# Routed experts in two phases of 24 blocks, and another order of work between the two layers

## The chip, the cores and the metric

The kernel runs on one core of a Trainium2 chip. The metric is the device time of one execution in microseconds (us); the median of three runs of the kernel before is 383.34 us (382.43 to 383.94). The profiled execution took 383.63 us, and its trace spans 381.7 us of it.

## The reference

Two transformer layers over x of 4 batches x 512 tokens x 128 features, all in fp32, with 77 context tokens per batch. Cut to what matters here:

```python
x = x + xattn(_layernorm(x), ctx, ...)     # layer 0: 16 heads of 8, tau and delta on the scores
x = x + ffn(_layernorm(x), U1, V1, b1, U2, V2, b2)   # low rank: 128 -> 32 -> 512, gelu, 512 -> 32 -> 128
x = x + xattn(_layernorm(x), ctx, ...)     # layer 1, other weights
...
# last: mixture of experts over all 2048 tokens, 8 experts, each token goes to its best 2
logits = x_flat @ gate_w.T
probs = softmax(logits); topk_probs, topk_idx = top_k(probs, 2)
hidden = relu(einsum('th,ehf->tef', x_flat, w1) + b1)      # 128 -> 512, for the chosen experts
all_out = einsum('tef,efh->teh', hidden, w2) + b2          # 512 -> 128
y = sum(gathered * topk_probs)
x = x + y
```

## The kernel before, in words

**The attention rounds.** Rounds r = 0 to 3 are the batches of layer 0, rounds 4 to 7 those of layer 1. A round has 16 heads in 8 steps (STEPS) of two heads. In a step TensorE (PE) makes the scores of two heads, ScalarE (ACT) takes their exponential, and PE multiplies by the values ("values"), which land in the PSUM bank nd. Beside this, in the same steps, the next round is prepared: "q" (query product), "qh" and "ql" (its high part by ACT, its low part by VectorE, DVE), and "a", sixteen products whose row maxima DVE takes; "mt" and "mx" turn these maxima and write them out; SyncE (SP) spreads queries and maxima over partitions by DMA. The previous round ends in "evac", "nt", "norm", "bt", "ot", "o" and "resid" (denominators, transposes, output product, residual). ends_at (L61 on) says in which step of the next round ot, o and resid stand.

**The order.** One Python list, SCHEDULE, holds the work of PE, ACT and DVE: BEFORE_0, the rounds of layer 0, BETWEEN, the rounds of layer 1, LATE. Each of the three engines walks through the same list and issues what is its own, in that order, with semaphore waits; an item that waits holds everything behind it on its engine. SP and GpSimd (POOL) have their own hand-written order.

**Between the layers.** The low-rank FFN of layer 0 for batch b is "ftr" (transpose), "fp" (product with U1), "hidden" (four products, then four gelus by ACT), "fq" (product with U2), "fo" (product with V2 and the residual). "stats" and "apply" are the layer norms; n = 8 to 11 belong to layer 1. POOL makes the reciprocal roots of a norm ("norm(n)"). ftr of batch 2 stands in step 7 of round 3, fp of batch 2 right behind "evac" of round 3, before the first "hidden". "stats", 10, "apply", 10, "tr", 6 and "xt", 6 stand behind "mt", 4 and before the last products that precede the scores of round 4.

**Routing.** For each batch b: stats; "tile 0" to "tile 3" (ACT writes the normed rows to xm), "transpose", "logits" (PE, then DVE), "exp" (ACT), "choose" (DVE: rank of each expert, which two are chosen), "count" (PE: tokens before this one with the same expert), "place" (DVE: the row of the sorted array to which each token's copy goes). scatter_rows(b) on POOL writes the rows of a batch to the DRAM array sorted_rows by eight indirect DMAs. The rows of each expert are contiguous and are padded up to whole blocks of 128. After the last place, block_table (DVE) computes for each of 40 blocks (4096 / 128 + 8) its expert and its first row; pad_experts writes 128 padding rows behind each expert's last row, four by SP and four by ACT.

**The blocks.** SP waits for the pads, the rows of all four batches and the table, then load_blocks loads the rows of a block into one of eight slots (UNROLL = 8); block n is loaded when block n - 8 has been weighed. PE: turn_rows(n + 1) (a transpose), first_product(n), second_product(n - 1), each product four fp32 matmuls. DVE: own_weights(n) (copy of the expert's w1), take_up(n + 1) (copy of the turned rows), finish(n - 2) (adds the bias). ACT: relu of four pieces, then weigh(n - 2). POOL: one indirect DMA per block sends the results to DRAM. The 40 blocks are five turns of eight in a hardware loop (Fori; the first and last turns are written out on some engines); each turn reads its experts from a packed word (experts_of, L440). At the end SP waits for all sends, loads the results of the four batches, DVE adds both choices to x, SP stores.

## Time and profile before

| | |
|---|---|
| median of three runs | 383.34 us (382.43 to 383.94) |
| the profiled execution | 383.63 us, span 381.7 us |
| PE, share of the span | 78% (296.6 us) |
| DVE, ACT, POOL | 52%, 49%, 35% |
| mean granted TensorE clock | 0.889 of full |
| layer 0 ends (scores of the last head) | about 100 us |
| first scores of layer 1 | about 164.6 us |
| first product of the first block | 281.4 us |
| last results sent | about 368 us |

All times below are in us from the start of the span. The chain of work that ended last follows each step back to what released it; the timeline lists the instructions in order, with the idle time of the engine before them and its releaser in brackets; the table of windows gives the busy time of each engine and the granted clock (1.00 is 2.4 GHz, 0.50 is 1.2 GHz) in stretches.

### The profile page before, as it was taken

What the parts mean: (1) busy time and instruction counts of PE and PEld (TensorE: products, weight loads), DVE (VectorE), ACT (ScalarE), POOL (GpSimd) and SP (SyncE); (2) the same over time, 40 slices, a digit from 0 to 9 for tenths busy, and PEclk for the clock granted to TensorE, in tenths of its full rate; (3) what the DMA queues carried; (4) which work ended last, traced back from release to release, by engine and by line L of the source; (5) the groups of instructions that cost most, each with busy time, mean ns of one, the idle gap of its engine ahead of it and who ended that gap; (6) DMA issues with size and microseconds to landing.
All of it is one profiled execution on the core that took longest, in us unless ns stands there. A gap on an engine that the chain in (4) does not pass through costs nothing.

```text
span 381.7 us, 6642 instructions
## 1 busy us (share of the span) xinstructions
PE 296.6 (78%) x1678; PEld 192.4 (50%) x1679; DVE 199.1 (52%) x677; ACT 187.6 (49%) x446; POOL 134.9 (35%) x181
## 2 busy tenths in 40 slices
PE   7877788988757768488888985845959999999930
PEld 3444244533324335253444442533459998899920
DVE  7676454846425355354646376457324455555515
ACT  7114676676473150237666873320016676677730
POOL 5662520214205010504001117767603544545540
PEclk9999999999997785559999998675969999999985
DMA  7422110139000210102100001101321222222117
GB/s 245 139 83 86 51 58 31 51 99 445 37 0 2 86 45 10 36 1 88 61 29 1 5 3 59 39 33 62 117 56 52 63 75 66 73 66 67 44 54 310
DMA packets 17847, 27.95 MB, mean 73 GB/s; under 512 B 3809, under 2 KB 11018, under 8 KB 17546
## 3 DMA queue, kind: packets, MB, share of 16 engines
q1 hardware_dynamic: 14906, 21.82, 16.7%
q0 software_dynamic: 2352, 5.14, 3.9%
q10 hardware_dynamic: 560, 0.65, 0.6%
q8 instruction: 12, 0.20, 0.2%
q14 instruction: 17, 0.14, 0.1%
HBM read 13.77 MB, written 7.21 MB: 55 GB/s over the span
## 4 chain that ended last, share of the span: by engine, by line
PE 56%; DVE 17%; POOL 8%; issue 7%; ACT 7%; DMA 3%; SPq 0%; DVEq 0%; ACTq 0%; POOLq 0%
PE mring L1201 10%; PE sc L1209 10%; PE nd L1153 6%; PE sc L1140 6%; PE mring L1129 6%; DVE maxima L890 5%; POOL sorted_rows L600 4%; PE ring L1118 3%; PE ring L1248 2%; DVE xn L850 2%; PE sc L1227 2%; PE ring L1162 2%; ACT probs L702 2%; DVE ln_stats L838 2%; PE ring L1194 1%
## 5 line engine op out<-in xcount | busy, mean ns | idle before, releaser
L702 ACT ACTIVATE probs<-sc 77x512 f32<-77x512 f32 x128 | 68.5, 590 | 37.0 <-PE sc L1140 36.7
L890 DVE TENSOR_REDUCE maxima<-mring 128x4 f32<-128x308 f32 x128 | 56.3, 474 | 44.9 <-PE mring L1129 42.3
L804 ACT ACTIVATE probs<-mring,e_b 128x128 f32<-128x128 f32 x160 | 45.8, 368 | 49.8 <-PE mring L1201 49.7
L688 POOL DMA_INDIRECT results<-probs,goes_to x40 | 39.9, 998 | 53.7 <-ACT probs L794 53.1
L1129 PE MATMUL mring<-ka,qs 128*128 128x308 f32 x128 | 44.9, 407 | 12.0 <-DVE maxima L890 10.5
L606 POOL TENSOR_SCALAR ln_var<-ln_mv 128x4 f32<-128x4 f32 x16 | 3.9, 241 | 141.1 <-DVE ln_mv L841 140.8
L1140 PE MATMUL sc<-qs,ka 128*77 128x512 f32 x128 | 48.7, 456 | 3.6 <-ACT probs L702 3.6
L1209 PE MATMUL sc<-w,probs 128*128 x320 | 44.7, 284 | 0.7 <-ACT probs L804 0.7
L1201 PE MATMUL mring<-xs,hid 128*128 128x128 f32 x320 | 44.5, 284 | 0.4 <-DVE hid L1059 0.4
L1129 PEld LDWEIGHTS mring<-ka,qs 128*128 128x128 f32 x128 | 26.3, 211 | 36.1 <-DVE maxima L890 22.2
L1201 PEld LDWEIGHTS mring<-xs,hid 128*128 128x128 f32 x320 | 40.5, 199 | 1.3 <-DVE hid L1059 0.7
L1209 PEld LDWEIGHTS sc<-w,probs 128*128 128x128 f32 x320 | 39.5, 194 | 1.5 <-issue 1.1
L600 POOL DMA_INDIRECT sorted_rows<-hid,slots x32 | 31.4, 980 | 21.1 <-DVE slots L1015 12.5
L1153 PE MATMUL nd<-probs,vm 128*32 128x512 f32 x256 | 35.0, 618 | 3.3 <-ACT nds L728 1.6
L1054 DVE COPY xs<-ring 128x128 f32<-128x128 f32 x40 | 11.6, 291 | 44.1 <-PE ring L1194 44.0
L1227 PE MATMUL sc<-zeros 128*128 128x512 f32 x58 | 30.7, 675 | 1.4 <-DVE zeros L1079 1.4
L1140 PEld LDWEIGHTS sc<-qs,ka 128*77 128x77 f32 x128 | 17.4, 151 | 21.6 <-ACT probs L702 16.9
L1059 DVE COPY hid<-w 128x512 f32 x40 | 17.4, 435 | 4.4 <-PE mring L1201 2.2
L1227 PEld LDWEIGHTS sc<-zeros 128*128 128x128 f32 x58 | 12.1, 220 | 14.3 <-issue 13.1
L1118 PE MATMUL ring<-ident,xn 128*128 128x128 f32 x48 | 8.0, 292 | 13.1 <-DVE xn L850 6.7
L794 ACT ACTIVATE probs<-probs,hid 128x128 f32<-128x128 f32 x40 | 16.6, 415 | 1.6 <-DVE probs L1065 1.5
L1194 PE MATMUL ring<-ident,hid 128*128 128x128 f32 x40 | 11.5, 287 | 5.4 <-DMA hid<-sorted_rows 3.5
(140 smaller groups left out, 404.3 us busy)
## 6 DMA issues: line engine op xcount, KB each, us to landing
qs<-qh SPq DMA_DIRECT2D x16, 256.0 KB, 2.4
w<-in_w SPq DMA_DIRECT2D x2, 2048.0 KB
hid<-sorted_rows SPq DMA_DIRECT2D x40, 72.0 KB, 1.8
qs<-ql SPq DMA_DIRECT2D x8, 256.0 KB, 2.4
probs<-results SPq DMA_DIRECT2D x4, 512.0 KB, 4.8
x<-in_x SPq DMA_DIRECT2D x4, 256.0 KB, 4.1
out<-x SPq DMA_DIRECT2D x4, 256.0 KB, 2.3
results<-probs,goes_to POOLq DMA_INDIRECT x40, 2.3
```

The source lines that it names most:

```text
L600: pool.indirect_dma_start(out=sorted_rows, out_offset=bass.IndirectOffsetOnAxis(ap=to, axis=0), in_=xm[:, b % 2, t], in_offset=None).then_ ...
L688: pool.indirect_dma_start(out=results, out_offset=bass.IndirectOffsetOnAxis(ap=goes_to[:, u:u + 1], axis=0), in_=ys[:, u], in_offset=None) ...
L702: nc.scalar.activation(probs[0:CTX, g % PROB_SLOTS], sc[0:CTX, g % SC_BANKS], ACT.Exp).then_inc(exp_done, 1)
L804: ins = nc.scalar.activation(ht[:, u % 2, i], mring[:, u % 2, 128 * i:128 * i + 128], ACT.Relu, bias=e_b1[:, bass.ds(e[u] * FF_BLOCKS + i, ...
L890: drains(nc.vector.tensor_reduce(maxima[:, r % 2, t, c::GROUPS], src, AX.X, ALU.max), "a", r, i)
L1118: ins = nc.tensor.transpose(bank(*u)[:, 128 * t:128 * t + 128], src[:, t], ident[:])
L1129: fills(nc.tensor.matmul(bank("a", r, i)[:, 0:PER_GROUP * CTX], qs[:, r % Q_SLOTS, c, 128 * t:128 * t + 128], ka[:, r % KA_SLOTS, c], star ...
L1140: nc.tensor.matmul(sc[0:CTX, g % SC_BANKS], ka[:, r % KA_SLOTS, c, CTX * j:CTX * j + CTX], qs[:, r % Q_SLOTS, c], start=True, stop=True).t ...
L1153: ins = nc.tensor.matmul(nd[32 * j:32 * j + 32], vm[:, b, c, j], probs[:, (HEADS * r + PER_GROUP * c + j) % PROB_SLOTS], start=(c % 2 == 0 ...
L1201: ins = nc.tensor.matmul(mring[:, u % 2, 128 * i:128 * i + 128], w1_own[:, u % 2, 128 * i:128 * i + 128], xs[:, u % 2], start=True, stop=True)
L1209: ins = nc.tensor.matmul(sc[:, u % 2, 0:DIM], ht[:, u % 2, i], w2[:, bass.ds(e * FF + i * DIM, DIM)], start=(i == 0), stop=(i == FF_BLOCKS ...
L1227: nc.tensor.matmul(sc[:, 0], zeros[:, 0:128], zeros[:], start=True, stop=True)
```

## The change

It does four things.

- **Two phases.** Batches 0 and 1 are sorted, padded and given a table of 24 blocks (2048 / 128 + 8) of their own (phase 0), batches 2 and 3 another (phase 1): 48 blocks in place of 40. block_table and pad_experts are called once per phase. Routing of batches 0 and 1 is moved earlier within rounds 6 and 7.
- **Blocks in the schedule.** Loops are gone; each block is an item of SCHEDULE. Blocks 0 to 8 stand between the steps of the routing of batch 3, table 1 between blocks 8 and 9. Blocks wait for the table, the pads and the rows of their own phase only. The turned rows land in sc bank 2 and nd, no longer in ring. The 14 warm-up products before the blocks become 6 before the first rows.
- **Results in two parts.** The results of batches 0 and 1 are loaded after block 35 has been loaded and added to x after blocks 39 and 42; batches 2 and 3 follow after the last block.
- **The order between the layers** and ends_at: see the diff.

The core of the diff (renamed tiles, constants of the arrays and the removed loops are left out):

```diff
-          (3, 4): [("fp", 1)], (3, 5): [("v", 1, 2)], (3, 6): [("stats", 6)], (3, 7): [("apply", 6), ("ftr", 2)],
+          (3, 4): [("fp", 1)], (3, 5): [("v", 1, 2)], (3, 6): [("stats", 6)], (3, 7): [("apply", 6)],
...
-ROUTE_AT = {(6, 0): [("stats", 0)], (6, 1): [("tile 0", 0)], (6, 2): [("tile 1", 0)], (6, 3): [("tile 2", 0)],
-            (6, 4): [("tile 3", 0)], (6, 7): [("transpose", 0)],
-            (7, 0): [("stats", 1), ("logits", 0)], (7, 1): [("exp", 0), ("choose", 0), ("tile 0", 1)],
-            (7, 2): [("tile 1", 1)], (7, 3): [("tile 2", 1), ("count", 0)], (7, 4): [("tile 3", 1), ("place", 0)],
-            (7, 5): [("transpose", 1)], (7, 6): [("logits", 1), ("stats", 2)], (7, 7): [("exp", 1), ("choose", 1), ("count", 1)]}
-ON_VECTOR = (0, 1, 2, 4, 5, 6, 7, 8, 9)
-WARM_BEFORE, WARM_MOE = 4, 14
+ROUTE_AT = {(6, 0): [("stats", 0)], (6, 1): [("tile 0", 0), ("tile 1", 0)], (6, 2): [("tile 2", 0)],
+            (6, 3): [("tile 3", 0)], (6, 4): [("transpose", 0)], (6, 5): [("logits", 0)], (6, 6): [("exp", 0), ("choose", 0)],
+            (6, 7): [("stats", 1), ("count", 0), ("place", 0)],
+            (7, 0): [("tile 0", 1)], (7, 1): [("tile 1", 1), ("tile 2", 1)], (7, 2): [("tile 3", 1)], (7, 3): [("transpose", 1)],
+            (7, 4): [("logits", 1)], (7, 5): [("exp", 1), ("choose", 1)], (7, 6): [("count", 1), ("stats", 2)],
+            (7, 7): [("place", 1)]}
+ON_VECTOR = (0, 1, 2, 4, 5, 6, 7, 8, 9, 10)
+WARM_BEFORE = 4
...
-BETWEEN = [("values", 3, 3), ("evac", 3, 1), ("fp", 2), ("hidden", 0), ("nt", 3, 1), ("norm", 3, 1), ("bt", 3), ("fq", 0), ("hidden", 1),
-           ("ot", 3), ("o", 3), ("resid", 3), ("fo", 0), ("stats", 8), ("stats", 7), ("fq", 1), ("hidden", 2), ("apply", 8),
-           ("tr", 4), ("xt", 4), ("q", 4), ("qh", 4), ("ql", 4), ("fo", 1), ("apply", 7), ("ftr", 3), ("fp", 3), ("stats", 9),
-           ("fq", 2), ("hidden", 3), ("apply", 9), ("fo", 2), ("tr", 5), ("xt", 5), ("q", 5), ("qh", 5), *tiles_of(4, range(4)),
-           ("fq", 3), *tiles_of(4, range(4, 8)), ("fo", 3), *tiles_of(4, range(8, 16)), ("exp table",), ("mt", 4), ("mx", 4),
-           ("ql", 5), ("stats", 10), ("apply", 10), ("tr", 6), ("xt", 6), ("v", 1, 3), *tiles_of(5, range(6))]
-
+BETWEEN = [("values", 3, 3), ("evac", 3, 1), ("hidden", 0), ("nt", 3, 1), ("norm", 3, 1), ("ftr", 2), ("bt", 3), ("ot", 3),
+           ("fp", 2), ("hidden", 1), ("fq", 0), ("o", 3), ("resid", 3), ("fo", 0), ("stats", 8), ("stats", 7), ("hidden", 2),
+           ("fq", 1), ("apply", 8), ("tr", 4), ("xt", 4), ("q", 4), ("qh", 4), ("fo", 1), ("apply", 7), ("ql", 4), ("ftr", 3),
+           ("stats", 9), ("fp", 3), ("fq", 2), ("hidden", 3), ("apply", 9), ("fo", 2), ("tr", 5), ("xt", 5), ("q", 5), ("qh", 5),
+           *tiles_of(4, range(4)), ("stats", 10), ("fq", 3), *tiles_of(4, range(4, 8)), ("fo", 3), ("exp table",),
+           *tiles_of(4, range(8, 12)), ("ql", 5), *tiles_of(4, range(12, 16)), ("apply", 10), ("mt", 4), ("mx", 4),
+           ("tr", 6), ("xt", 6), ("v", 1, 3), *tiles_of(5, range(6))]
 
...
-    return (4, 5, 5) if r % BATCH == BATCH - 1 else (5, 6, 7)
+    return (4, 5, 5) if r % BATCH >= BATCH - 2 else (5, 6, 7)
...
-LATE = [("values", LAST, 3), ("evac", LAST, 1), ("route", "place", 1), *(("route", "tile %d" % t, B2) for t in range(TILES)),
-        ("nt", LAST, 1), ("norm", LAST, 1), ("bt", LAST), ("ot", LAST), ("route", "transpose", B2), ("o", LAST), ("resid", LAST),
-        ("route", "stats", B3), ("route", "logits", B2), ("route", "exp", B2), ("warm", 2), ("route", "choose", B2),
-        ("route", "count", B2), ("route", "place", B2), *(("route", "tile %d" % t, B3) for t in range(TILES)),
-        ("route", "transpose", B3), ("route", "logits", B3), ("route", "exp", B3),
-        ("route", "choose", B3), ("route", "count", B3), ("route", "place", B3)]
+PHASES, RESULTS_AT = 2, 36
+
+
+def blocks(*which):
+    return [("block", n) for n in which]
+
+
+LATE = [("values", LAST, 3), ("evac", LAST, 1), *(("route", "tile %d" % t, B2) for t in range(TILES)),
+        ("nt", LAST, 1), ("norm", LAST, 1), ("bt", LAST), ("ot", LAST), ("table", 0), ("route", "transpose", B2),
+        ("o", LAST), ("resid", LAST), ("route", "stats", B3), ("pads",), ("route", "logits", B2), ("route", "exp", B2),
+        ("route", "choose", B2), ("route", "count", B2), ("warm", 6), ("first rows",), ("route", "place", B2), *blocks(0),
+        *(("route", "tile %d" % t, B3) for t in range(TILES)), *blocks(1), ("route", "transpose", B3), *blocks(2),
+        ("route", "logits", B3), *blocks(3), ("route", "exp", B3), *blocks(4), ("route", "choose", B3), *blocks(5),
+        ("route", "count", B3), *blocks(6), ("route", "place", B3), *blocks(7, 8), ("table", 1), *blocks(*range(9, 40)),
+        ("combine", 0), *blocks(40, 41, 42), ("combine", 1), *blocks(*range(43, 48)), ("last blocks",),
+        ("combine", 2), ("combine", 3)]
...
+PHASE_BLOCKS = TOKENS * TOPK // PHASES // 128 + EXPERTS
+BLOCKS = PHASES * PHASE_BLOCKS
+SPARE = EXPERTS
+PHASE_ROWS = EXPERTS * REGION + SPARE * 128
+PHASE_TILES = TOKEN_TILES // PHASES
...
+        def pad_experts(eng, phase, experts):
+
+            eng.wait_ge(pads_known, phase + 1)
             for e in experts:
-                at_row = eng.value_load(pad_at[0:1, e:e + 1], min_val=0, max_val=(EXPERTS - 1) * REGION + TOKENS)
-                eng.dma_start(sorted_rows[bass.ds(at_row, 128), :], io["pad_rows"][128 * e:128 * e + 128]).then_inc(pads_sent, 16)
+                at_row = eng.value_load(pad_at[0:1, phase, e:e + 1], min_val=0, max_val=PHASES * PHASE_ROWS - 128)
+                eng.dma_start(sorted_rows[bass.ds(at_row, 128), :],
+                              io["pad_rows"][phase, 128 * e:128 * e + 128]).then_inc(pads_sent[phase], 16)
+
+        def xbank(n):
+
+            return nd if n % 2 else sc[:, SC_BANKS - 1]
+
+        experts = {}
+
+        def experts_at(eng, n):
+
+            if n % PHASE_BLOCKS == 0:
+                eng.wait_ge(table_done, n // PHASE_BLOCKS + 1)
+            if n % UNROLL == 0:
+                experts[eng] = experts_of(eng, n // UNROLL)
+            return experts[eng]
...
+            def load_block(n):
+                u, phase = n % UNROLL, n // PHASE_BLOCKS
+                if n % PHASE_BLOCKS == 0:
+                    sp.wait_ge(pads_sent[phase], 16 * (EXPERTS + 1))
+                    for b in (2 * phase, 2 * phase + 1):
+                        sp.wait_ge(rows_sent[b], 16 * TILES * TOPK)
+                    sp.wait_ge(table_done, phase + 1)
+                first = sp.value_load(blk_row[0:1, n:n + 1], min_val=0, max_val=PHASES * PHASE_ROWS - 128)
+                wait(sp, ys_weighed, n - UNROLL + 1)
+                sp.dma_start(rows[:, u], sorted_rows[bass.ds(first, 128), :]).then_inc(rows_in[u], 16)
+
+            def load_results(b):
+                src = results[2 * SEQ * b:2 * SEQ * (b + 1), :].rearrange("(p m) d -> p (m d)", p=128)
+                sp.dma_start(yt[b], src).then_inc(yt_in[b], 16)
+
+            def store(b):
+                sp.wait_ge(x_final, b + 1)
+                sp.dma_start(out[b], x[:, b]).then_inc(x_out, 16)
+
+            pad_experts(sp, 0, range(0, EXPERTS, 2))
+            for n in range(PHASE_BLOCKS):
+                load_block(n)
+            pad_experts(sp, 1, range(EXPERTS))
+            for n in range(PHASE_BLOCKS, RESULTS_AT):
+                load_block(n)
+            for u in range(UNROLL):
+                sp.wait_ge(ys_sent[u], 16 * TURNS // PHASES)
+            load_results(0)
+            load_results(1)
+            for n in range(RESULTS_AT, BLOCKS):
+                load_block(n)
+            store(0)
+            store(1)
             for u in range(UNROLL):
                 sp.wait_ge(ys_sent[u], 16 * TURNS)
+            load_results(2)
+            load_results(3)
+            store(2)
+            store(3)
...
+            norm(3 * BATCH)
+            norm(3 * BATCH + 1)
+            scatter_rows(0)
+            norm(3 * BATCH + 2)
+            scatter_rows(1)
+            norm(3 * BATCH + 3)
+            scatter_rows(2)
+            for n in range(7):
+                send_results(n)
+            scatter_rows(3)
+            for n in range(7, BLOCKS):
...
+            def block_at(n):
+                u, e = n % UNROLL, experts_at(dve, n)
+                own_weights(n, u, e[u])
+                if n + 1 < BLOCKS:
+                    take_up(n + 1, (u + 1) % UNROLL)
+                if n >= 2:
+                    finish(n - 2, (u - 2) % UNROLL, e[u - 2], (n - 2) // UNROLL)
...
+            def block_at(n):
+                u = n % UNROLL
+                if n + 1 < BLOCKS:
+                    turn_rows(n + 1, (u + 1) % UNROLL, (n + 1) // UNROLL)
+                first_product(n, u)
+                e = experts_at(pe, n)
+                if n:
+                    second_product(n - 1, (u - 1) % UNROLL, e[u - 1])
...
+                elif kind == "first rows":
+                    pe.wait_ge(exp_done, HEADS * ROUNDS)
+                    pe.wait_ge(nd_copied, 2 * ROUNDS)
+                    turn_rows(0, 0, 0)
+                elif kind == "block":
+                    block_at(*which)
+                elif kind == "last blocks":
+                    second_product(BLOCKS - 1, UNROLL - 1, experts[pe][UNROLL - 1])
...
```

## Rows read from the trace of the kernel before

**Rows 1.** The page, part 2: granted TensorE clock in tenths, forty slices of 9.5 us.
```profile
PEclk9999999999997785559999998675969999999985
```
**Rows 2.** Table of windows: stretch, its length, busy time of each engine, granted clock, DMA.
```profile
232.70:236.70 4.00, 0.00 (x0) 0.00 (x0) 3.69 (x14) 0.00 (x0) 3.09 (x4) 0.83 0.16 55
...
281.40:285.40 4.00, 4.00 (x18) 4.00 (x19) 1.17 (x4) 1.14 (x4) 0.00 (x0) 0.50 0.28 69
```
**Rows 3.** The chain that ended last, between the layers: start, length, what.
```profile
101.50 1.12 DVE xn L850 x4
...
107.32 2.43 ACT hid L767 x4
...
117.67 0.87 DVE ln_stats L838 x4
...
154.91 0.78 DVE ln_stats L838 x4
...
160.13 1.11 PE ring L1118 x4
...
164.78 0.85 PE sc L1140 x2
```
**Rows 4.** Timeline of the routing after the last round: start, length, engine, line.
```profile
236.71 0.64 PE L1187 MATMUL ring<-chosen,before 128*128 128x32 f32 x2 [4.04 <-DVE chosen L995]
...
239.71 0.60 ACT L728 ACTIVATE nds<-nd 128x512 f32<-128x512 f32 x1 [7.65 <-PE nd L1153]
...
246.14 0.69 DVE L871 TENSOR_TENSOR x<-ring,xb 128x512 f32<-128x512 f32 x1 [3.81 <-PE ring L1162]
...
251.85 0.41 PE L1187 MATMUL ring<-chosen,before 128*128 128x32 f32 x2 [3.20 <-DVE chosen L995]
...
262.77 13.88 PE L1227 MATMUL sc<-zeros 128*128 128x512 f32 x28
263.00 0.77 DVE L1008 TENSOR_TENSOR offset<-ring,offset 128x8 f32<-128x8 f32 x4 [0.93 <-PE ring L1188]
...
264.99 0.15 DVE L1023 CAST pad_at<-offset 1x8 int32<-1x8 f32 x1
...
270.68 0.17 DVE L1049 CAST blk_row<-blk_f 1x40 int32<-1x40 f32 x1
```
**Rows 5.** The chain that ended last, from the last scatter to the first block.
```profile
265.36 1.00 POOL sorted_rows L600
...
274.32 2.27 DMA sorted_rows<-hid,slots
...
279.43 0.32 PE ring L1194
...
281.38 2.07 PE mring L1201 x8
```
**Rows 6.** The same chain within the blocks: first products of one turn and the next.
```profile
318.20 0.89 PE mring L1201 x8
...
329.89 0.89 PE mring L1201 x8
...
332.65 1.15 PE mring L1201 x8
```
**Rows 7.** Lines L463, L462 (pads) and L552 (block load, window 320 to 322) on SP: ns min/median/max.
```profile
L463 SPq DMA_DIRECT2D sorted_rows<-in_pad_rows x4: 467/543/662, 266.2 to 270.3; - x4
...
L462 SPq TENSOR_LOAD <-pad_at x4: 272/332/494, 265.2 to 269.5; - x4
...
L552 SPq DMA_DIRECT2D hid<-sorted_rows x1: 333/333/333, 321.0 to 321.0; - x1
```
**Rows 8.** Line L1054 (take_up): idle time of DVE before it, us and times.
```profile
  PE ring L1194: 44.0, 38
```
**Rows 9.** Timeline of the end: the first and the last of DVE's eight additions.
```profile
373.76 0.69 DVE L1110 TENSOR_TENSOR x<-x,probs 128x512 f32<-128x512 f32 x1 [6.78 <-DMA probs<-results]
...
378.54 0.69 DVE L1112 TENSOR_TENSOR x<-x,probs 128x512 f32<-128x512 f32 x1
```

219 lines of the change are left out of this document (87 added, 132 removed).

## The prediction

> **What bounds the kernel now.** I first read the clock and the table of windows, to see which stretches are slow. TensorE runs at 2.4 GHz in the rounds and in the blocks, and at 1.2 GHz over much of two stretches: between the layers and in the routing [rows 1]. Then I followed the chain that ended last. Between the layers it is a relay of small steps over all engines: norm statistics, gelus, transposes [rows 3]. In the routing it hops between DVE and a waiting PE [rows 4], and then hangs on POOL alone: eight indirect DMAs from 265.36, the last landed at 274.32 + 2.27, the first block's rows turned at 279.43, its first product at 281.38 [rows 5]. From there PE bounds everything: first products follow each other in (329.89 - 318.20) / 6 = 1.95 us, and 2.76 us where one turn of eight ends and the next begins [rows 6]. The last 8 us are loads, additions and stores [rows 9]. So the change has three things to gain, the two relays and part of the tail, and one sure price: eight more blocks on the bounding engine.
>
> **Between the layers.** Before, ftr of batch 2 waits for the norm applied at 101.50, and values and fp stand behind it; the first gelus start at 107.32 [rows 3]. Now hidden 0 needs neither. The last exponentials of round 3 end at about 100, values, evac and a table load take 3.8 us more, so gelus can start near 103.8: 3.5 us earlier. fo 0 moves ahead likewise; I put stats 8 (117.67 before [rows 3]) at 113.3. Statistics of norm 9 go in front of fp 3 on DVE, which takes about 1.7 us more from the wait for tr 5. DVE gets 1.2 us of stats 10 inside the products "a" of round 4: -5.5 us by the end of them. Then, before, stats 10 starts at 154.91, POOL's roots and ACT's apply follow, and tr 6 comes at 160.13 [rows 3]; now stats 10 is done earlier, the apply is on DVE (1.1 us), and tr 6 follows mt 4 at once: about 4 us. The scores of round 4, at 164.78 before [rows 3], then come 9.5 us earlier. Bounds: -6 (a ring bank or a late "ql" takes a part) and -12 (the denser order also lifts the clock for part of the stretch). ends_at for rounds 2 and 6 moves the same instructions by a step beside ACT's exponentials: nothing, or 0.5 us either way.
>
> **Rounds 6 and 7.** Routing of batch 1 before left PE idle for 4.04 us at its count [rows 4], with no exponential left to hide it. Now count follows choose by one step for both batches; a choose takes DVE 3.2 us (the wait at 251.85 [rows 4]), of which a step covers about half. Two stalls of 1.5 us inside the rounds, less one of 0.6 that goes: the last exponentials end 2.4 us later (not counting the shift above), but evac, at 239.71 before [rows 4], comes right after values, at 235.5.
>
> **Up to the first block.** From evac to the count of batch 2 was 251.85 - 239.71 = 12.1 us [rows 4]. Table 0 now sits on DVE within it. The table of 40 blocks took 270.68 + 0.17 - 264.99 = 5.9 us [rows 4]; with 24 its four widest operations shrink, I take 5.3. DVE was idle 3.81 us there [rows 4], so it adds 1.5, and PE at 2.4 GHz gives some back: count 2 at 248.9. Six warm-up products are 12 of the 28 instructions that took 13.88 us, the slow ones first [rows 4]: 6.9 us. The first rows are turned at about 256.7. Those rows are not late: place 1 is done near 234.2, a scatter takes 276.6 - 265.36 = 11.2 us and 2.8 more to a turned block [rows 5], so 248.5. DVE then places batch 2 (264.99 - 263.00 = 2.0 us [rows 4]) in front of block 0, and from turned rows to first product it was 281.38 - 279.43 = 1.95 us [rows 5]. First product: 260.7 in place of 281.4, **-20.7 us**, bounds -17 and -25 by the two clocks of the warm-up and the two stalls. POOL's scatter 2 and the held-back first sends are covered: eight slots of results give it until block 8 is finished; likewise scatter 3 behind send 6 (sends 1.3 us each against 1.95 per block, so the queue catches up). If that cover went, a block would wait for a send, 2 to 3 us. ACT's four pads stand behind table 0 and end before logits 2.
>
> **The blocks.** Eight more: 8 x 1.95 = **+15.6**. The loops go: a turn's end cost 2.76 - 1.95 = 0.8 us [rows 6], four times 3.2; reading the experts' word stays, PE's behind first_product: **-2.1**, between 0 and -3.2. The Trainium skill, "Runtime: NRT & Kernel Launch", section "Instruction fetch mechanics", says that fetching runs ahead only in sequence and that a taken branch can stall for it; by that rule straight code would give all 3.2 back, 1.1 us below my sum.
>
> **Routing of batch 3 between blocks 0 and 9.** DVE waits for take_up 44.0 / 38 = 1.16 us per block [rows 8]; that is all its room. choose 3 (3.2) stops PE for 2.5, place (2.0) for 1.3, logits for 0.9 because own_weights(3) is queued behind it, and table 1 (5.3) for 4.6. PE's own transposes, logits and count take 2.3. Sum 11.6; 1.0 for a half clock in parts of it: **+12.6** (9 to 19). After table 1 PE has been idle as long as in 232.70:236.70, where the clock fell; at 281.40:285.40 it took 4 us of full work at half speed to get it back [rows 2]: **+2**.
>
> **Pads of phase 1 on SP.** This is the step that I trust most. SP issues load 23 and then all eight pads of phase 1 before it may load block 24. 318.20 is block 17's first product [rows 6]; the load at 321.0 is block 23's [rows 7], 2.8 us after it. Pads follow each other in (270.3 - 266.2) / 3 = 1.38 us [rows 7] (a read of the row number, register work, 0.54 us of issue). From load 23: 1.1 to the first pad, 7 x 1.38 = 9.7, 0.5 for its issue, 2 for landing, 0.9 to load 24, 1.9 for its rows: 16.1, so 18.9 after block 17's first product. turn_rows(24) stands in front of first_product(23) and is due 6 x 1.95 - 0.1 = 11.6 after it: **+7.3**, and another clock restart, **+2**. Bounds: 3.5 (0.9 us a pad, close to a block load's rhythm, without ACT issuing beside it) and 9.
> The Trainium skill, "DMA: Bandwidth & Descriptors", section "Latency and other measured facts", puts the floor of a tensor_load at about 600 ns; here its median is 332 ns [rows 7], so the row decides; by the page's figure eight of them would make the stall 2.1 us longer.
>
> **Combine and the tail.** Each of combine 0 and 1 puts 1.4 us on DVE against 1.16 of room [rows 8]: +0.8 for both. The early loads and stores are covered by the 4.9 us by which a block's load leads its use; without that cover they would cost 2 to 4. At the end two batches are left instead of four: (378.54 + 0.69 - 373.76) / 2 = **-2.7** [rows 9].
>
> **Sum** against the profiled 383.63 (0.3 above the median): -9.5 - 20.7 + 15.6 - 2.1 + 12.6 + 2 + 7.3 + 2 + 0.8 - 2.7 = +5.3, thus 388.9 us.
>
> **Rivals.**
> - *The clock stays up* (faster). The denser order between the layers keeps PE at 2.4 GHz there, and stalls of 4.6 and 7.3 us don't lower it. For it: the clock was still 0.83 over four idle us [rows 2]. Against it: it fell right after. Price: about 6.5 us between the layers (11 pairs of "a" by 0.24, slow fq, fo, q, scores), both restarts and the 1.0: -11.5, 377.4. It decides for a gain once it gives more than 7.2 us. 0.17.
> - *The pads are hidden* or nearly: SP issues them faster alone, and no restart follows. -3.8 to -9.3: 380 to 385, say 383. 0.15.
> - *PE stays at 1.2 GHz through blocks 0 to 9*, because routing breaks the work up. For it: the clock fell in the routing before [rows 1]. At half clock a block takes 3.8 us and PE, not DVE, bounds: +7, 396. 0.15.
> - *The early phase isn't early*: counts of batches 0 and 1 stall PE by 4.04 each [rows 4] and place 1 slips: first block only 14 us earlier, 395.5. 0.05.
>
> **Chances.** Forecast as summed, with its own bounds 384 to 394: 0.48. Range 379.5 to 396.5: it takes in the hidden pads and the slow blocks, and cuts off most of the clock rival. 0.5% is 1.9 us, about what a measurement can tell from no change. Faster: the clock rival and a part of the pads: 0.21. Same: the rest of the pads and the low end of my own range: 0.14. Slower: 0.65.
>
> **What would show it.** Scores of round 4 near 155; the first block's product near 251 (260.7 less 9.5); a gap on PE of some 4.6 us behind block 8 with DVE in the table; a gap of some 7 us in front of block 23's first product that ends with SP's load of block 24; 1.2 GHz after both; about 1.95 us per block elsewhere; DVE's last additions over in half the time. The forecast fails if SP's pads cost under 1 us each, or if the stretch between the layers gives much more or less than 9.5.

## The result, and the profile of the changed kernel

The changed kernel takes **399.02 us** (median of 4 runs, 396.56 to 402.43) beside 382.88 us of the kernel before (380.06 to 383.94) on the same chip: a ratio of 1.044, with a 95% interval of 1.034 to 1.054. It is slower, as forecast, but by 16 us where the sum had 5, and it lies outside the range given. The profiled execution took 399.45 us (span 397.6), and its account is made against that one. Now and then an execution of a kernel is some per cent slower at a lower clock, and the medians and ratios here are taken without those.

The page of the changed kernel: span, busy time, granted clock.
```profile
span 397.6 us, 7106 instructions
PE 305.7 (77%) x1794; PEld 205.2 (52%) x1794; DVE 210.5 (53%) x736; ACT 196.3 (49%) x481; POOL 142.6 (36%) x187
PEclk9998999999997866999998976689879997999995
```
Forty slices of 9.9 us. Against [rows 1], the slow stretch between the layers (slices 13 to 16) is shorter. New are a dip in round 7 (slice 22), the two that were forecast, behind the second block table (29, 30) and in front of block 24 (34), and a small one in the first rounds (slice 4), to which I come at the end.

Divided at the points that both traces have (starts of exponentials and of first products, us from the start of the span), the 10.6 us between forecast and profile lie here:

| stretch | before | after | change | forecast |
|---|---|---|---|---|
| start to the end of round 3 | 99.4 | 102.7 | +3.3 | 0 |
| to the first exponential of round 4 | 65.8 | 52.2 | -13.6 | -9.5 |
| rounds 4 and 5 | 35.5 | 35.1 | -0.4 | 0 |
| rounds 6 and 7, to the last exponential | 30.7 | 40.0 | **+9.3** | +2.4 |
| to the first block's first product | 50.0 | 31.4 | -18.6 | -23.1 |
| to the end of the span | 100.3 | 136.2 | +35.9 | +35.5 |

The table of windows, the two rounds with the routing of batches 0 and 1: the kernel before, and then the changed one (stretch, length, busy time and instructions of PE, PEld, DVE, ACT and POOL, granted clock, DMA).
```profile
200.70:217.20 16.50, 14.33 (x87) 7.13 (x85) 8.83 (x32) 12.31 (x26) 2.29 (x6) 1.00 0.01 2
217.20:231.40 14.20, 12.68 (x86) 7.29 (x90) 8.15 (x34) 11.39 (x26) 4.33 (x7) 1.00 0.04 12
```
```profile
190.00:211.60 21.60, 16.17 (x99) 9.06 (x99) 12.48 (x48) 12.45 (x27) 1.78 (x5) 0.98 0.01 3
211.60:230.00 18.40, 13.73 (x79) 6.88 (x81) 8.30 (x36) 11.36 (x25) 10.19 (x14) 0.87 0.09 33
```
Before, PE is busy for 87 and 89% of these two rounds and ACT for 75 and 80%: there is little room. After, ACT has the same work (12.45 and 11.36 us) spread over 9.3 us more. PE's busy time grows by 2.9 us (29.90 for 27.01), at a granted clock of 0.98 and 0.87 where both rounds had 1.00; the other 6.4 us are idle time of PE. Where the engines wait stands in the timeline of the end of both rounds in the changed kernel (start, length, engine, line, tile; in brackets the idle time before it and what ended it).
```profile
202.98 1.16 PE L1218 MATMUL ring<-wo,ot 128*128 128x128 f32 x8
203.97 0.96 PE L1233 MATMUL ring<-gate,xtm 128*128 128x8 f32 x8
...
204.97 0.19 DVE L1035 TENSOR_REDUCE lmax<-ring 128x4 f32<-128x32 f32 x1
205.25 1.08 ACT L756 ACTIVATE probs<-sc 77x512 f32<-77x512 f32 x2 [2.01 <-PE sc L1196]
...
206.96 0.19 DVE L1042 TENSOR_REDUCE rsum<-expl 128x4 f32<-128x32 f32 x1 [1.58 <-ACT expl L850]
...
210.18 0.19 DVE L1061 TENSOR_TENSOR hid<-second_at,chosen 128x32 f32<-128x32 f32 x1
210.25 0.38 PE L1243 MATMUL ring<-chosen,before 128*128 128x32 f32 x2 [2.22 <-issue]
...
210.84 2.08 PE L1196 MATMUL sc<-qs,ka 128*77 128x512 f32 x4
...
211.57 1.07 ACT L756 ACTIVATE probs<-sc 77x512 f32<-77x512 f32 x2 [3.67 <-PE sc L1196]
...
227.89 0.64 PE L1243 MATMUL ring<-chosen,before 128*128 128x32 f32 x2 [3.47 <-DVE chosen L1058]
...
229.49 1.07 ACT L756 ACTIVATE probs<-sc 77x512 f32<-77x512 f32 x2 [3.70 <-PE sc L1196]
```
The choice of batch 0 is a run of DVE operations, each of which needs the one before, from 206.96 on, and the count can start at 210.25. The count stands one step behind it in PE's order, ahead of the next scores. So PE waits 2.22 us, the scores come late, and ACT waits 3.67 us for them. In round 7 the same happens with 3.47 and 3.70. The logits (L1233) hold scores without a wait of PE: output product and logits stand one behind the other ahead of the scores, PE is busy with them, and ACT waits 2.01 us at 205.25.

From the last exponential to the first block, to be held against [rows 4, 5]; the timeline of the changed kernel:
```profile
234.68 0.60 ACT L782 ACTIVATE nds<-nd 128x512 f32<-128x512 f32 x1 [4.11 <-PE nd L1209]
...
242.25 0.17 DVE L1114 CAST blk_row<-blk_f 1x24 int32<-1x24 f32 x1
...
248.04 0.63 PE L1243 MATMUL ring<-chosen,before 128*128 128x32 f32 x2 [7.77 <-DVE chosen L1058]
...
248.91 8.36 PE L1281 MATMUL sc<-zeros 128*128 128x512 f32 x12
...
261.36 1.77 PE L1257 MATMUL mring<-xs,hid 128*128 128x128 f32 x8 [3.86 <-DVE hid L1124]
```
Evac to the count of batch 2 takes 13.4 us, as forecast. But evac starts 4.7 us behind the last exponential and not 1.7, since PE is late there and the products ahead of it run at half clock after the stall at 227.89 (values take 1.94 and 1.88 us where they take 1.06 at full clock), and the twelve warm-up products take 8.4 us and not 6.9.

The blocks: first products that waited, then SP's queue, PE at block 24 and the clock around both stops.
```profile
270.77 1.16 PE L1257 MATMUL mring<-xs,hid 128*128 128x128 f32 x8 [0.89 <-DVE hid L1124]
...
277.75 1.16 PE L1257 MATMUL mring<-xs,hid 128*128 128x128 f32 x8 [2.67 <-DVE hid L1124]
...
284.75 1.16 PE L1257 MATMUL mring<-xs,hid 128*128 128x128 f32 x8 [0.92 <-DVE hid L1124]
...
293.47 2.07 PE L1257 MATMUL mring<-xs,hid 128*128 128x128 f32 x8 [4.56 <-DVE hid L1124]
```
```profile
312.73 2.47 SPq L583 DMA_DIRECT2D hid<-sorted_rows  x2
...
315.98 9.57 SPq L477 DMA_DIRECT2D sorted_rows<-in_pad_rows  x8
328.20 16.46 SPq L583 DMA_DIRECT2D hid<-sorted_rows  x11
```
```profile
330.10 0.48 PE L1250 MATMUL sc<-ident,hid 128*128 128x128 f32 x1 [6.38 <-DMA hid<-sorted_rows]
```
```profile
287.00:291.00 4.00, 1.91 (x17) 1.65 (x15) 3.59 (x18) 2.03 (x8) 2.04 (x3) 1.00 0.18 53
291.00:295.00 4.00, 1.53 (x7) 1.53 (x8) 2.82 (x15) 0.00 (x0) 3.08 (x4) 0.68 0.15 53
...
326.00:330.00 4.00, 0.00 (x0) 0.00 (x0) 0.00 (x0) 0.00 (x0) 0.00 (x0) 0.57 0.19 53
330.00:334.00 4.00, 3.90 (x21) 3.91 (x22) 1.11 (x5) 1.43 (x5) 0.00 (x0) 0.57 0.29 70
334.00:338.00 4.00, 4.00 (x38) 4.00 (x38) 2.49 (x10) 2.50 (x10) 2.12 (x2) 1.00 0.22 58
```
These are the gaps that the forecast named, in their places. The choice takes 2.67 us out of PE (2.5 forecast), the second table 4.56 (4.6). Eight pads leave SP from 315.98 on, 9.57 us from the first to the end of the last, load 24 follows at 328.20, and PE has waited 6.38 us for it; from 326 to 330 none of the five engines is busy.

### The profile page after: what moved, and what is told of

Its sections match the earlier page's. It is cut to its first block, busy times and chain, and to the rows that moved or that the text cites. A ratio compares the mean times of both kernels' runs of the same rounds, so it can differ in the third digit from the quotient of the medians.

```text
span 397.6 us, 7106 instructions
## 1 busy us (share of the span) xinstructions
PE 305.7 (77%) x1794; PEld 205.2 (52%) x1794; DVE 210.5 (53%) x736; ACT 196.3 (49%) x481; POOL 142.6 (36%) x187
## 4 chain that ended last, share of the span: by engine, by line
PE 54%; DVE 21%; ACT 7%; issue 7%; DMA 4%; POOL 3%; SPq 2%; DVEq 1%; ACTq 0%; POOLq 0%
PE mring L1257 10%; PE sc L1265 8%; PE nd L1209 7%; PE sc L1196 5%; PE mring L1185 5%; DVE maxima L942 5%; PE sc L1281 2%; PE ring L1174 2%; PE ring L1310 2%; DVE xn L902 2%; ACT probs L756 2%; PE ring L1218 2%; DVE ln_stats L890 2%; PE ring L1325 2%; PE ring L1362 1%
## 5 line engine op out<-in xcount | busy, mean ns | idle before, releaser
L862 ACT ACTIVATE probs<-mring,e_b 128x128 f32<-128x128 f32 x192 | 54.9, 368 | 68.3 <-PE mring L1257 67.2
L729 POOL DMA_INDIRECT results<-probs,goes_to x48 | 48.0, 1001 | 58.7 <-ACT probs L854 56.9
L1257 PE MATMUL mring<-xs,hid 128*128 128x128 f32 x384 | 56.1, 293 | 13.9 <-DVE hid L1124 13.9
L1257 PEld LDWEIGHTS mring<-xs,hid 128*128 128x128 f32 x384 | 51.1, 207 | 15.6 <-DVE hid L1124 15.6
L1265 PE MATMUL sc<-w,probs 128*128 x384 | 55.5, 290 | 0.7 <-ACT probs L862 0.7
L1265 PEld LDWEIGHTS sc<-w,probs 128*128 128x128 f32 x384 | 49.2, 201 | 2.5 <-issue 1.6
L648 POOL DMA_INDIRECT sorted_rows<-hid,slots x32 | 31.4, 980 | 25.7 <-DVE slots L1078 16.9
L1281 PE MATMUL sc<-zeros 128*128 128x512 f32 x38 | 22.7, 743 | 1.5 <-DVE zeros L1152 1.5
L1119 DVE COPY xs<-nd 128x128 f32<-128x128 f32 x24 | 7.0, 291 | 26.0 <-PE nd L1250 26.0
L640 POOL CAST ka<-ks 32x308 fp32r<-32x308 f32 x28 | 12.6, 451 | 7.2 <-PE sc L1196 4.1
L682 POOL TENSOR_TENSOR xb<-x,wide 128x512 f32<-128x512 f32 x12 | 15.1, 1267 | 0.1
```

Of the source, the lines that this page charges most:

```text
L648: pool.indirect_dma_start(out=sorted_rows, out_offset=bass.IndirectOffsetOnAxis(ap=to, axis=0), in_=xm[:, b % 2, t], in_offset=None).then_ ...
L729: pool.indirect_dma_start(out=results, out_offset=bass.IndirectOffsetOnAxis(ap=goes_to[:, u:u + 1], axis=0), in_=ys[:, u], in_offset=None) ...
L862: ins = nc.scalar.activation(ht[:, u % 2, i], mring[:, u % 2, 128 * i:128 * i + 128], ACT.Relu, bias=e_b1[:, bass.ds(e[u] * FF_BLOCKS + i, ...
L1257: ins = nc.tensor.matmul(mring[:, u % 2, 128 * i:128 * i + 128], w1_own[:, u % 2, 128 * i:128 * i + 128], xs[:, u % 2], start=True, stop=True)
L1265: ins = nc.tensor.matmul(sc[:, u % 2, 0:DIM], ht[:, u % 2, i], w2[:, bass.ds(e * FF + i * DIM, DIM)], start=(i == 0), stop=(i == FF_BLOCKS ...
L1281: nc.tensor.matmul(sc[:, 0], zeros[:, 0:128], zeros[:], start=True, stop=True)
```

## The experiments

Ratios are against runs of the kernel before on the same chip as each experiment, with 95% intervals; "rounds" are lengths between first exponentials, and the last one ends at the last exponential. There is one trace of each kernel.

**The old division of exponentials.** Back to the old ends_at in the changed kernel, for rounds 2 and 6.
```diff
-    return (4, 5, 5) if r % BATCH >= BATCH - 2 else (5, 6, 7)
+    return (4, 5, 5) if r % BATCH == BATCH - 1 else (5, 6, 7)
```


> The changed kernel with one edit undone: ends_at gives (4, 5, 5) again for the last batch of a layer only, so the residual of rounds 1 and 5 stands in step 7 and not in step 5. Theory A (the early residual holds what is queued behind it on DVE): in round 2 it delayed the apply of norm 4 and with it PE, 1.6 us; in round 7 it delayed choose of batch 1 by 1.8 us, and the wait of PE at its count falls from 3.47 to about 1.7 us. Together 3 to 5 us, time about 395. Theory B (these delays are the clock's chance and not the order's): no change, 399.

398.23 us, ratio 1.040 (1.030 to 1.050): no measurable difference from the changed kernel, B's side of the two. But round 2 lasts 17.2 us and not 18.9, so the new division costs 1.7 us there, where I had priced "nothing, or 0.5". The row behind it is in the changed kernel's round 2: the residual on DVE now stands a step earlier, ahead of the apply of norm 4, and the transposes of norm 4 stand in PE's order ahead of scores, and wait.
```profile
84.20 0.66 PE L1174 MATMUL ring<-ident,xn 128*128 128x128 f32 x4 [1.41 <-DVE xn L902]
```
Every kernel here with the new division has a round 2 of 18.9 us, every one without it 17.2 or 17.3. Round 6 takes that gain back: 23.0 us, not 21.6. That isn't the division: among the kernels with the early routing of the changed kernel, the early routing alone (old division) has 21.6 and the pads spread (new division) 23.1. What differs is the clock. Where the round lasts 23 us its granted clock is 0.88 or 0.89 and PE is busy for 17.7 to 18.0 us; where it lasts 21.6, they are 0.97 or 0.98 and 16.0 to 16.2. Theory A had one more sign, PE's wait at the count of batch 1 falling to 1.7 us; it stays at 3.47.

**The pads spread.** SP sends one pad of the second phase behind each of the loads 16 to 23.
```diff
             for n in range(PHASE_BLOCKS):
                 load_block(n)
-            pad_experts(sp, 1, range(EXPERTS))
+                if n >= PHASE_BLOCKS - EXPERTS:
+                    pad_experts(sp, 1, [n - (PHASE_BLOCKS - EXPERTS)])
```


> The changed kernel, with the eight pads of phase 1 issued by SP one behind each of the loads of blocks 16 to 23 and not all behind load 23. Theory A (SP's queue is what block 24 waits for): the gap of 6.4 us in front of block 23's first product goes, and with it the blocks at 1.2 GHz behind it, 1.7 us; time 390 to 392. Theory B (block 24 would wait anyway, for the rows of batch 3 or for the pads to land): less than 3 us, 396 or more.

391.5 us, the median of only two executions (390.03 and 393.06), ratio 1.022 (1.009 to 1.035): theory A by the time, with an interval that also reaches to B. The trace is of an execution of 398.21 us, so only SP's pace and the blocks are read from it. In it the wait in front of block 24 shrinks but doesn't go. The intervals from one take-up of rows on DVE to the next are 4.39 and 3.41 us there, against 8.75 and 3.31 in the changed kernel: 4.3 us less. PE's row, and SP's last pad and the loads behind it:
```profile
328.98 0.33 PE L1251 MATMUL sc<-ident,hid 128*128 128x128 f32 x1 [2.17 <-DMA hid<-sorted_rows]
```
```profile
322.97 0.54 SPq L477 DMA_DIRECT2D sorted_rows<-in_pad_rows  x1
325.82 4.82 SPq L583 DMA_DIRECT2D hid<-sorted_rows  x5
```
In this kernel SP issues a load and a pad in some 2.5 us (loads at 306.71, 309.17, 311.69), against 1.95 us for a block, so it falls behind over the eight. From the last pad to load 24 it is 2.85 us, 1.5 more than between the pads and loads before it: load 24 also waits for the last pad to land, which was a part of theory B.

**The new order between the layers alone**, in the kernel before: its BETWEEN list, apply 10 on DVE, ftr 2 out of round 3; one phase of 40 blocks, old routing, old ends_at.
```diff
-          (3, 4): [("fp", 1)], ... (3, 7): [("apply", 6), ("ftr", 2)],
+          (3, 4): [("fp", 1)], ... (3, 7): [("apply", 6)],
-ON_VECTOR = (0, 1, 2, 4, 5, 6, 7, 8, 9)
+ON_VECTOR = (0, 1, 2, 4, 5, 6, 7, 8, 9, 10)
```


> The kernel before, with only the new order between the layers (BETWEEN, ftr of batch 2 out of round 3, apply of norm 10 on DVE); ends_at, routing, table and loops as before. Theory A (the two parts add up; the traces show 13.6 us less from the end of round 3 to the first exponential of round 4): 369 to 370. Theory B (part of that gain needs the rest of the change, or is given back in the routing): 373 or more, as the forecast's 9.5.

**372.63 us, ratio 0.973 (0.964 to 0.982).** The part between the layers works, and better than I had it. The windows of that stretch: in the kernel before, here, and in the changed kernel.
```profile
99.40:165.20 65.80, 43.50 (x174) 23.32 (x167) 28.66 (x89) 21.83 (x37) 15.24 (x23) 0.73 0.08 26
```
```profile
102.60:154.20 51.60, 37.00 (x174) 20.38 (x167) 29.54 (x93) 19.90 (x33) 14.85 (x21) 0.88 0.09 33
```
```profile
102.70:154.90 52.20, 38.06 (x174) 20.82 (x167) 29.34 (x93) 19.84 (x33) 14.84 (x21) 0.84 0.09 33
```
PE does the same 174 instructions in 37.0 us of busy time in place of 43.5, at a granted clock of 0.88 in place of 0.73. So of the 14.2 us up to 6.5 are the clock, the price that it had in the rival where the clock stays up, and the rest are relays that are shorter. (In the changed kernel it is up to 5.4 of 13.6 us.) The time lies between A and B: in the profiled run the first rounds took 3.2 us more than before, in code that this change touches in one step only (see the last section), which took a part of the gain back.

**The two phases alone**: the changed kernel with the old order between the layers and the old ends_at.
```diff
-BETWEEN = [("values", 3, 3), ("evac", 3, 1), ("hidden", 0), ("nt", 3, 1), ("norm", 3, 1), ("ftr", 2), ...
+BETWEEN = [("values", 3, 3), ("evac", 3, 1), ("fp", 2), ("hidden", 0), ("nt", 3, 1), ("norm", 3, 1), ...
```

> The changed kernel with the old order between the layers and the old ends_at: the two phases, the early routing and the blocks in the schedule alone. Theory A (the parts add up): 399 + 13.6 less the 3 to 5 of ends_at, 408 to 410. Theory B (the phases alone are about as good as before, and what is lost comes from how both orders meet): under 400.

406.4 us, ratio 1.063 (1.050 to 1.076), a little under the 408 to 410 of theory A. The two halves of the change pull in opposite directions, and add up: 381.1 (before, in these runs) - 8.5 for the one and + 25.3 for the other gives 397.9, and both together measured 398.2 with the same ends_at.

**The counts one step later**, in the changed kernel, with the place of batch 1 behind the rounds.
```diff
-            (6, 7): [("stats", 1), ("count", 0), ("place", 0)],
-            (7, 0): [("tile 0", 1)], ...
-            (7, 6): [("count", 1), ("stats", 2)], (7, 7): [("place", 1)]}
+            (6, 7): [("stats", 1)],
+            (7, 0): [("count", 0), ("place", 0), ("tile 0", 1)], ...
+            (7, 6): [("stats", 2)], (7, 7): [("count", 1)]}
```


> The changed kernel with the count of batch 0 moved from step (6, 7) to (7, 0), together with its place, the count of batch 1 from (7, 6) to (7, 7), and the place of batch 1 to the head of the work after the rounds. Nothing is left out. Theory A (the products of the count stand in TensorE's order before DVE has chosen, and hold the scores behind them): the idle stretches of 2.2 us and 3.5 us in front of the two counts go, rounds 6 and 7 together last 33 to 36 us and not 40.0, and with up to 1 us for the place of batch 1 the time is 393 to 396 us. Theory B (DVE itself is late in these rounds, because the choice costs it more than there is room for, wherever the count stands): the two rounds stay at 38 us or more together, the time at 397.5 us or more.

396.36 us, ratio 1.035 (1.028 to 1.041), and rounds 6 and 7 last 39.6 us together: theory B by the rounds, between the two by the time. PE's waits ahead of the counts did shrink, from 2.22 and 3.47 us to 1.59 and 0.30, but another took their place. ACT, start of round 7:
```profile
211.54 1.08 ACT L756 ACTIVATE probs<-sc 77x512 f32<-77x512 f32 x2 [0.56 <-PE sc L1196]
...
216.59 0.49 ACT L841 ACTIVATE hid<-x,ln_shift,ln_rstd 128x128 f32<-128x128 f32 x1 [3.98 <-POOL ln_shift L673]
```
The statistics of batch 1 stand behind the choice in DVE's order, POOL's roots come after them, and the tile of batch 1 waits for those on ACT, ahead of the exponentials. My story of the count alone was too small: the early routing put choice, statistics, count, place and tile into three successive steps, and whichever is moved, the next is late.

**The routing of batches 0 and 1 in its old steps**, in the kernel with the old ends_at. All of the two phases stays.
```diff
-            (6, 3): [("tile 3", 0)], (6, 4): [("transpose", 0)], (6, 5): [("logits", 0)], (6, 6): [("exp", 0), ("choose", 0)],
+            (6, 4): [("tile 3", 0)], (6, 7): [("transpose", 0)],
+            (7, 0): [("stats", 1), ("logits", 0)], (7, 1): [("exp", 0), ("choose", 0), ("tile 0", 1)],
...
```

> The kernel of the experiment with the old division of exponentials, with the routing of batches 0 and 1 in rounds 6 and 7 also put back to the steps that it had in the kernel before (the place of batch 1 at the head of the work after the rounds). All else of the two phases stands. Theory A (the early routing costs about 9 us in rounds 6 and 7): round 6 falls from 23.0 to 16.5 to 17.5 us, round 7 from 18.3 to about 14.5 us, some 1 to 2 us come back between the last round and the first block because the place of batch 1 lies there, and the time is 388.5 to 391.5 us, against 398.2 us. Theory B (the rounds are longer for another reason in the new program, such as where its instructions lie): the rounds stay at 38 us or more together and the time at 396 us or more.

392.81 us, ratio 1.026 (1.020 to 1.032), 5.4 us less than with the early routing. Its windows:
```profile
190.40:207.00 16.60, 14.41 (x88) 7.15 (x86) 8.91 (x32) 12.36 (x26) 2.30 (x6) 1.00 0.01 2
207.00:221.20 14.20, 12.69 (x86) 7.29 (x90) 8.18 (x34) 11.40 (x26) 4.34 (x7) 1.00 0.03 12
221.20:256.00 34.80, 18.43 (x71) 10.51 (x63) 19.80 (x93) 4.20 (x11) 17.19 (x22) 0.70 0.20 64
```
The rounds are back at 30.8 us (41.3 with the early routing and this ends_at), which is theory A in full. The time missed A's 391.5 by 1.3 us because more comes back behind the rounds than I allowed: 34.8 us up to the first product where the changed kernel has 31.4. The wait of 4.04 us for the choice of batch 1 [rows 4] is there again, with its length unchanged.

**The early routing alone**, added to the kernel with the new order between the layers; one phase.
```diff
-            (7, 0): [("stats", 1), ("logits", 0)], (7, 1): [("exp", 0), ("choose", 0), ("tile 0", 1)],
+            (6, 5): [("logits", 0)], (6, 6): [("exp", 0), ("choose", 0)], (6, 7): [("stats", 1), ("count", 0), ("place", 0)],
...
```

> The kernel before with the new order between the layers (372.6 us), and with the new steps of the routing of batches 0 and 1 alone added; one phase of 40 blocks as before. Theory A (the early routing costs by itself, whatever comes after the rounds): rounds 6 and 7 last 21 to 23 and about 18 us in place of 16.5 and 14.2, 8 to 10 us more, of which the stretch behind them gives back 1 to 2 us since the place of batch 1 is gone from it: 379 to 381.5 us. Theory B (the cost comes only with the two phases): 371 to 374 us.

379.93 us, ratio 0.996 (0.992 to 0.999), 7.3 us more than the 372.63 without it: theory A. Rounds 6 and 7 last 21.6 and 19.1 us. The cost belongs to the early routing and needs no second phase; in one phase it buys nothing.

**Loops written out** in the kernel with the new order between the layers.
```diff
-            with pe.Fori(1, TURNS - 1) as turn:
-                moe_blocks(turn)
+            for turn in range(1, TURNS - 1):
+                moe_blocks(turn)
```


> The kernel before with the new order between the layers (372.6 us), and with the hardware loops over the blocks of experts written out on SP, ACT, DVE and PE. Theory A (the end of a turn costs what my forecast took for it, 2.1 us in all): 370 to 371.3 us, and the first interval of each turn is as long as the others. Theory B (straight code costs the fetch of its instructions instead, and the turns give nothing): 372 us or more.

**370.26 us, ratio 0.967 (0.959 to 0.975): the fastest kernel of this study**, 3.3% under the kernel before. Of the loops 2.4 us came off (2.1 forecast), with intervals that overlap. In the traces the intervals between take-ups at the ends of the four turns fall from 2.54, 3.08, 2.73 and 2.36 us to 2.1 to 2.2 us, 2.0 us in all. About 0.2 us stays at each turn, so the Trainium skill's rule ("Runtime: NRT & Kernel Launch", section "Instruction fetch mechanics"), by which all 3.2 us would come back, gives somewhat more than the trace shows; reading the experts' word stays in the turn in both kernels.

**The routing of batch 3 in pieces**, in the changed kernel. DVE's choice goes in three pieces, the places in two, the table in eight, one before each block up to 18; POOL sends two more results ahead of scatter 3.
```diff
-        ... ("route", "choose", B3), *blocks(5),
-        ("route", "count", B3), *blocks(6), ("route", "place", B3), *blocks(7, 8), ("table", 1), *blocks(*range(9, 40)),
+        ("route", "choose a", B3), *blocks(5), ("route", "choose b", B3), *blocks(6), ("route", "choose c", B3), *blocks(7),
+        ("route", "count", B3), *blocks(8), ("route", "place a", B3), *blocks(9), ("route", "place b", B3), *blocks(10),
+        *(i for n in range(11, 19) for i in (("table part", 1), ("block", n))), *blocks(*range(19, 40)),
```


> The changed kernel with the work of DVE for the routing of batch 3 cut into smaller pieces: the choice in three pieces ahead of blocks 5, 6 and 7, the places in two ahead of blocks 9 and 10, the second block table in pieces ahead of blocks 11 to 18; POOL sends the results of blocks 0 to 8 ahead of the scatter of batch 3. Theory A (a block has room on DVE for a small piece, and only the long pieces let TensorE wait and its clock fall): the stretch from the first block's product to that of block 10 keeps its 36 us or loses up to 4 us, the clock stays up from block 4 on, and the time is 6 to 9 us less, 390 to 393 us. Theory B (the routing costs what its operations last on DVE, in small pieces as in long ones, because a block has no room): 397 us or more.

391.00 us, ratio 1.020 (1.013 to 1.027): 8.0 us less, theory A. DVE's operations are the same, so what was paid is not what they last but the idle time that a long run of them leaves on PE, and the half clock behind it. (POOL's order changed in the same edit, and its share was not tried by itself.) In the trace no block from 5 to 18 takes over 2.75 us from one take-up to the next, while the changed kernel has 4.65, 4.0, 6.39 and 4.16 us among them.

**All mends together**: old ends_at, old routing steps for batches 0 and 1, pieces, pads behind loads 16 to 23. The diffs are the four above, on one kernel.

> All mends together: the changed kernel with the old division of exponentials, the routing of batches 0 and 1 in the steps of the kernel before, the routing of batch 3 in pieces, and the pads of the second phase sent one behind each of the loads 16 to 23. Theory A (the costs that the experiments named add up): from 392.8 us, 4 us less for the pads and 6 to 9 us less for the routing: 380 to 383 us, which is still 8 us or more above the kernel with the new order between the layers alone, because eight more blocks of 1.95 us stay. Theory B (the pieces run into the pads, or give nothing): 386 us or more. If two phases were worth it once mended, it would come out at 372 us or less.

376.26 us, ratio 0.984 (0.978 to 0.991): 4 us better than theory A. Its clock, and the stretch of blocks from the first product to 312:
```profile
PEclk9999959999999699599999996678999999999995
```
```profile
254.20:312.00 57.80, 54.43 (x435) 51.11 (x436) 33.83 (x144) 36.89 (x129) 35.90 (x37) 0.97 0.28 84
```
Both clock restarts are gone, and PE is busy for 54.4 of 57.8 us. The surplus lies at the pads: by the two intervals at block 24 their spreading alone took 4.3 us off, here it is 8.0 (2.15 and 1.90 us for 8.75 and 3.31). The likely reason, not tried by itself: the pieces stretch blocks 9 to 16 to 2.0 to 2.4 us, close to SP's 2.5 us for a load and a pad, and the wait at block 24 is gone: its interval is 2.15 us.

**The pads behind loads 13 to 20** instead, else the same.
```diff
-                if n >= PHASE_BLOCKS - EXPERTS:
-                    pad_experts(sp, 1, [n - (PHASE_BLOCKS - EXPERTS)])
+                if 13 <= n < 21:
+                    pad_experts(sp, 1, [n - 13])
```

> As the kernel with all mends, but the pads stand behind the loads 13 to 20, so that three loads without a pad are left in which SP can catch up before the second phase begins. Theory A (SP needs 2.5 us for a load and a pad, against 1.95 us for a block, and was late for the second phase): TensorE's wait ahead of block 24 falls to under 1 us, 1 to 3 us less than the kernel with the pads behind 16 to 23. Theory B (the wait ahead of block 24 is for the pads' landing or for the rows' scatter): within 1 us of it.

376.05 us, ratio 0.982 (0.975 to 0.988): the same. There was no wait left to remove, so this run can't tell the two theories apart.

**The early routing with room**, in the kernel with all mends: each count stands two steps behind its choice and not one. The main lines:
```diff
+            (6, 6): [("exp", 0), ("choose", 0)],
+            (7, 0): [("stats", 1), ("count", 0)], (7, 1): [("place", 0), ("tile 0", 1)],
+            (7, 5): [("exp", 1), ("choose", 1)], (7, 6): [("stats", 2)], (7, 7): [("count", 1)]}
...
```


> The kernel with all mends (376.3 us, pads behind 16 to 23), but with the routing of batches 0 and 1 early again, spaced so that two steps lie between each choice and its count: batch 0 up to its choice in step (6, 6) as in the changed kernel, its count in (7, 0) and its place in (7, 1); batch 1 one step behind that, its choice in (7, 5), its count in (7, 7), its place at the head of the work after the rounds; nothing of the routing in step (6, 7). Theory A (what the early routing cost is the distance of one step between the choice on DVE, 3.3 us of operations that depend on one another, and the count on TensorE, not its being early): rounds 6 and 7 together last 31 to 33 us, the wait ahead of the count of batch 1 behind the rounds (4.0 us) is gone, and the time is 372 to 375 us. Theory B (it costs at any distance, because a step leaves no room for it on one of the engines): 35 us or more for the two rounds, and 377 us or more.

378.10 us, ratio 0.987 (0.981 to 0.992), and 36.4 us for rounds 6 and 7: theory B. Waits that the spacing leaves, at the logits of batch 0, at its count and at the tile of batch 1:
```profile
204.86 1.03 PE L1253 MATMUL ring<-gate,xtm 128*128 128x8 f32 x8 [0.77 <-ACT ot L791]
```
```profile
211.21 0.38 PE L1263 MATMUL ring<-chosen,before 128*128 128x32 f32 x2 [1.60 <-issue]
```
```profile
215.22 0.49 ACT L844 ACTIVATE hid<-x,ln_shift,ln_rstd 128x128 f32<-128x128 f32 x1 [2.03 <-POOL ln_shift L676]
```
The room takes off 4 to 5 us of the two rounds (40.7 or 41.3 to 36.4), 5.6 us over the old steps remain. A part of them is PE's own busy time, 28.5 us where the kernel before has 27.0, at a granted clock of 0.91 in round 7. Which of the waits makes up the rest was not tried by itself.

## Why the prediction was wrong, step by step

- **Rounds 6 and 7: this step failed.** It read "two stalls of 1.5 us inside the rounds, less one of 0.6 that goes: the last exponentials end 2.4 us later". The rounds grew by 9.3 us, 6.9 more than the sum had. Two things were wrong in it. I set the choice (3.2 us [rows 4]) against a step of which I let half cover it, though PE's count waited 2.2 and 3.5 us. And I counted only that one hop. Transposes, logits, count and the statistics behind the choice each sit in an in-order queue ahead of scores or exponentials or makes one of them wait, in rounds where PE and ACT have no room (14.3 and 12.3 of 16.5 us busy). The runs bear this out from both sides: old steps, 30.8 us; early steps alone, 40.7 us. Moving one hop (the counts) only moved the wait.
- **Up to the first block**, part of the same failure: -23.1 forecast from the last exponential on, -18.6 measured. 3.0 of the 4.5 lie ahead of evac, some 2.2 of them the half clock behind the stall of count 1, 1.5 in the warm-up. The 13.4 us from evac to count 2 were right to a tenth. The rival "the early phase isn't early" named this mechanism with the right kind of stall, and had a chance of 0.05 and a price of 6.7 us; measured were 11.4 us (6.9 and 4.5).
- **ends_at: missed.** "Nothing, or 0.5 us either way" was +1.7 in round 2. I had looked at ACT, on which the exponentials move, and not at who holds PE's queue.
- **Between the layers: right mechanism, undersized.** -9.5 forecast, -13.6 measured, beyond my own bound of -12. The steps came where they were put: against the end of round 3 the first gelus are 3.6 us earlier (3.5 forecast), the statistics of norm 8 5.1 (4.4). The clock's share, up to 5.4 us, which I had put into a rival, came in this stretch, and only there. This hid 4.1 us of the miss above. And it is luck that the scores of round 4 start near 155 as forecast (154.68): this stretch was 4.1 us too short and the first rounds 3.3 too long.
- **Blocks and routing of batch 3: right.** From the first product to that of block 11 the changed kernel needs 38.8 us, the kernel before 23.9: 14.9 more, against 12.6 + 2. Each wait came where it was put.
- **Pads on SP: right.** 6.4 us of wait for 7.3, and a restart that cost 1.4 (the interval behind it was 3.31 for 1.95) for 2; by the two intervals, 8.2 us for 9.3. SP took 1.29 us a pad ((325.0 - 316.0) / 7), where I had 1.38.
- **Straight code, combine, tail: right, with one small miss.** The loops gave 2.0 to 2.4 for 2.1. The combines cost 1.6 us for 0.8 (intervals of 2.40, 2.50, 2.18 and 2.33 us beside them, against 1.95). From the last first product to the end it is 397.6 - 380.5 = 17.1 us, before 381.7 - 362.4 = 19.3: -2.2 for -2.7. The whole part behind the first product is off by 0.4 us, some of it luck: the pads took 1.1 us less than forecast, combines and tail 1.3 more.
- **The rivals.** The clock did not stay up at the two stops, PE did not stay at half speed through blocks 0 to 9 (the granted clock was 0.98 to 1.00 from 265 to 277 and 0.72 from 277 to 281, behind the choice), and the pads were not hidden.

So where the work was queued on an engine with a price per item, the sum held; where a step was to fit between others on all engines at once, it didn't. When the mends are in, two phases beat the kernel before (376.3) but not one phase with the same order between the layers (372.6, or 370.3 in straight code). Against the latter the first product comes 16.7 us earlier (254.2 for 270.9 us), but from there to the end it takes 119.3 us for 98.4: 20.9 more, of which the eight blocks are 15.6 at 1.95 us each.

## What to carry to other kernels

Before moving small steps into a dense loop, list for each of them which engine's in-order queue it enters, what stands behind it there, and how long its input takes from the step before; add up the hops, not the longest one. A run of dependent operations that must share an engine with a pipeline costs the idle time that it causes, so cut it into pieces no longer than the pipeline's slack: that was worth 8 us here with no operation less. And test the halves of a change apart: one half of this one was worth about 3% of the whole time, hidden under the other.
